# Front stage: both norms with tokens on partitions, the next image's norm between projection and convolution, double buffers

## The edit

Tokens are put on partitions: each 128x128 piece of x is turned by TensorE, the statistics of a token are taken once on VectorE along the free dimension, and both norms follow from the same mean and variance (the second norm's deviation is the square root of v (1 + 1e-5) + 1e-11). ScalarE applies scale and shift, once for xn and once for x + norm, which is now stored with tokens on partitions; GpSimd's addition is gone. The normed pieces are turned back on TensorE, and ScalarE applies gain and bias. The turns of image i + 1 stand among projection and convolution of image i on TensorE. Of the convolution, three blocks are on VectorE and one on TensorE, for the last image two and two. x, its turned form, the padded image, the convolved image and the projection's PSUM tile have two buffers. The loop over images is unrolled. In the mix stage the stored x + norm is added by one 256-column product with the identity instead of two transposing ones.

In the diff, lines that go away and are in the listing above are mostly left out.

```diff
--- before
+++ after
...
@@ -32,12 +32,25 @@
     CB = C // P
+    TB = L // P
     WP = W + 2
-    FREE = 16
-    PEB = 2
-    DVB = DB - PEB
-    XC = 2 * PEB + DVB
+    QT = 4
+    VX = 2 * DB
+    PEB = [1] * (B - 1) + [2]
+    DVMAX = DB - min(PEB)
+    FIRST = 11
+    E1, E2 = 1e-6, 1e-5
     numbers = []
+
+    def parts_to(i):
+        return sum(2 * n for n in PEB[:i])
+
+    def blocks_to(i):
+        return sum(DB - n for n in PEB[:i])
+
+    def taps_to(i):
+        return 9 * blocks_to(i)
+
     with ExitStack() as ctx:
         def sb(name, shape, dt=F32):
             return ctx.enter_context(nc.sbuf_tensor("fr_" + name, shape, dt))
...
             numbers.append(s.num)
             return s
+        x = sb("x", [P, 2, CB, L])
+        xt = sb("xt", [P, 2, TB, C])
+        xnt = sb("xnt", [P, TB, C])
+        xut = sb("xut", [P, TB, C])
         xn = sb("xn", [P, CB, L])
+        bst = sb("bst", [P, TB, 6])
+        mv = sb("mv", [P, TB, 2])
+        sd = sb("sd", [P, 2, TB])
+        rs = sb("rs", [P, 2, TB])
+        nm = sb("nm", [P, 2, TB])
+        rs1 = sb("rs1", [P, TB])
         win = sb("win", [P, CB, 2 * DI])
...
+        dconv = sb("dconv", [P, max(PEB), 9, P])
+        xpad = sb("xpad", [P, 2, DB, H + 2, WP])
+        cacc = sb("cacc", [P, DVMAX, L])
+        xco = sb("xco", [P, 2, DB, L])
         xct = sb("xct", [P, DB, L])
         sz = sb("sz", [P, DB, L])
+        xtp = ps("xtp", [P, 2, L // 2])
+        tbp = ps("tbp", [P, L // 2])
+        xip = ps("xip", [P, 2, L // 2])
         zp = ps("zp", [P, L // 2])
...
         @block.sync
...
+            x_in(1)
+            for i in range(B):
+                if i >= 2:
+                    turned_stored(i - 2)
+                if i + 2 < B:
+                    sp.wait_ge(s_xtp, QT * (i + 1))
+                    x_in(i + 2)
+                sp.wait_ge(s_xu, TB * (i + 1))
+                sp.dma_start(xu_d[i], xut[:]).then_inc(s_xust, 16)
+                sp.wait_ge(s_z, VX * (i + 1))
+                sp.dma_start(sz_d[i], sz[:]).then_inc(s_szst, 16)
+                if i >= 1:
+                    conv_stored(i - 1)
+            turned_stored(B - 2)
+            conv_stored(B - 1)
+            turned_stored(B - 1)
             sp.wait_ge(s_xust, 16 * B)
+            for k in range(2):
+                sp.wait_ge(s_xcst[k], 16 * B // 2)
             sp.wait_ge(s_xtst, 16 * B)
             sp.wait_ge(s_szst, 16 * B)
...
         @block.tensor
+            def turn(i, q):
+                n = QT * i + q
+                pe.wait_ge(s_x[i % 2], 16 * (i // 2 + 1))
+                if n >= 2:
+                    pe.wait_ge(s_xt, n - 1)
+                for t in range(2):
                     for c in range(CB):
+                        mm = pe.transpose(xtp[:, q % 2, t * C + c * P:t * C + (c + 1) * P],
+                                          x[:, i % 2, c, (2 * q + t) * P:(2 * q + t + 1) * P], ident[:])
+                mm.then_inc(s_xtp, 1)
+            def turn_back(i, u):
+                h, c = u // CB, u % CB
+                pe.wait_ge(s_xnt, TB * i + TB // 2 * (h + 1))
+                if QT * i + u > 0:
+                    pe.wait_ge(s_xn, QT * i + u)
+                for j in range(TB // 2):
+                    mm = pe.transpose(tbp[:, j * P:(j + 1) * P], xnt[:, TB // 2 * h + j, c * P:(c + 1) * P], ident[:])
+                mm.then_inc(s_tb, 1)
+            def project(i, v):
+                d, h = v // 2, v % 2
+                if d == 0:
+                    pe.wait_ge(s_xn, QT * i + CB * (h + 1))
+                if VX * i + v >= 2:
+                    pe.wait_ge(s_xi, VX * i + v - 1)
+                for c in range(CB):
+                    mm = pe.matmul(xip[:, v % 2, :], win[:, c, d * P:(d + 1) * P], halves(xn[:, c, :])[:, h, :],
+                                   start=(c == 0), stop=(c == CB - 1))
+                mm.then_inc(s_pxi, 1)
+                if VX * i + v >= 1:
+                    pe.wait_ge(s_z, VX * i + v)
+                for c in range(CB):
+                    mm = pe.matmul(zp[:], win[:, c, DI + d * P:DI + (d + 1) * P], halves(xn[:, c, :])[:, h, :],
+                                   start=(c == 0), stop=(c == CB - 1))
+                mm.then_inc(s_pz, 1)
+            def convolve(i, part, taps):
                 c, h = part // 2, part % 2
+                n = parts_to(i) + part
+                if taps[0] == 0:
+                    pe.wait_ge(s_xi, VX * i + 2 * c + 2)
+                    if n >= 2:
+                        pe.wait_ge(s_xcp, n - 1)
+                for t in taps:
                     r0 = t // 3 + h * (H // 2)
                     mm = pe.matmul(cvp[:, h, :], dconv[:, c, t, :],
+                                   xpad[:, i % 2, c, r0:r0 + H // 2, t % 3:t % 3 + W], start=(t == 0), stop=(t == 8))
+                if taps[-1] == 8:
+                    mm.then_inc(s_pcv, 1)
+            pe.wait_ge(s_id, 16)
+            for q in range(QT):
+                turn(0, q)
+            for u in range(2 * CB):
+                turn_back(0, u)
+            pe.wait_ge(s_w, 16 * 4)
+            for i in range(B):
+                more = i + 1 < B
+                for v in range(VX):
+                    project(i, v)
+                    if more and v < 2:
+                        turn(i + 1, 2 * v)
+                        turn(i + 1, 2 * v + 1)
+                if i == 0:
+                    pe.wait_ge(s_dcv, 1)
+                convolve(i, 0, range(9))
+                if more:
+                    turn_back(i + 1, 0)
+                    for r in range(3):
+                        convolve(i, 1, range(3 * r, 3 * r + 3))
+                        turn_back(i + 1, r + 1)
+                else:
+                    for part in range(1, 2 * PEB[i]):
+                        convolve(i, part, range(9))
         @block.scalar
+            def turned(i, q):
+                act.wait_ge(s_xtp, QT * i + q + 1)
+                act.activation(xt[:, i % 2, 2 * q:2 * q + 2, :], xtp[:, q % 2, :].rearrange("p (t c) -> p t c", c=C),
+                               ACT.Copy).then_inc(s_xt, 1)
+            def deviation(i):
+                act.wait_ge(s_mv, i + 1)
+                act.activation(sd[:, 0, :], mv[:, :, 1], ACT.Sqrt, bias=eps[:, 0:1])
+                act.activation(sd[:, 1, :], mv[:, :, 1], ACT.Sqrt, bias=eps[:, 1:2], scale=1.0 + E2).then_inc(s_sd, 1)
+            def normalise(i, lo, hi):
+                for t in range(lo, hi):
+                    if t == 0:
+                        act.wait_ge(s_nm, 2 * i + 1)
+                        if i > 0:
+                            act.wait_ge(s_tb, QT * i)
+                    act.activation(xnt[:, t, :], xt[:, i % 2, t, :], ACT.Identity, scale=rs[:, 1, t:t + 1],
+                                   bias=nm[:, 1, t:t + 1]).then_inc(s_xnt, 1)
+            def plus_normed(i):
+                act.wait_ge(s_nm, 2 * i + 2)
+                if i > 0:
+                    act.wait_ge(s_xust, 16 * i)
+                for t in range(TB):
+                    act.activation(xut[:, t, :], xt[:, i % 2, t, :], ACT.Identity, scale=rs1[:, t:t + 1],
+                                   bias=nm[:, 0, t:t + 1]).then_inc(s_xu, 1)
+            def affine(i, u):
+                h, c = u // CB, u % CB
+                act.wait_ge(s_tb, QT * i + u + 1)
+                act.activation(halves(xn[:, c, :])[:, h, :], tbp[:], ACT.Identity, scale=lng[:, c, 0:1],
+                               bias=lng[:, c, 1:2]).then_inc(s_xn, 1)
+            def gate(i, v):
+                if v == 0 and i > 0:
                     act.wait_ge(s_szst, 16 * i)
+                act.wait_ge(s_pz, VX * i + v + 1)
+                act.activation(halves(sz[:, v // 2, :])[:, v % 2, :], zp[:], ACT.Silu).then_inc(s_z, 1)
             def conv_out(i, part):
                 c, h = part // 2, part % 2
+                if part == 0 and i >= 2:
+                    act.wait_ge(s_xcst[i % 2], 16 * (i // 2))
+                    act.wait_ge(s_xct, DB * (i - 1))
+                act.wait_ge(s_pcv, parts_to(i) + part + 1)
+                act.activation(halves(xco[:, i % 2, c, :])[:, h, :], cvp[:, h, :], ACT.Silu,
+                               bias=bcv[:, c:c + 1]).then_inc(s_xcp, 1)
             def taps_out(i):
+                nb = DB - PEB[i]
+                for k in range(nb):
+                    c = PEB[i] + k
+                    act.wait_ge(s_tap, taps_to(i) + 8 * nb + k + 1)
+                    act.activation(xco[:, i % 2, c, :], cacc[:, k, :], ACT.Silu, bias=bcv[:, c:c + 1]).then_inc(s_xcd, 1)
+            def turn_out(i, c):
+                if c == 0:
+                    act.wait_ge(s_xcp, parts_to(i + 1))
+                    if i > 0:
+                        act.wait_ge(s_xtst, 16 * i)
+                if c == PEB[i]:
+                    act.wait_ge(s_xcd, blocks_to(i + 1))
+                act.activation(xct[:, c, :].rearrange("p (w h) -> p w h", h=H),
```

(250 more changed lines are left out.)

67 lines of the change are left out of this document (removed).

## The program it belongs to

```python
def _ln_c(v, eps=1e-6):                  # over the 256 channels
    m = jnp.mean(v, axis=1, keepdims=True); s = jnp.var(v, axis=1, keepdims=True)
    return (v - m) / jnp.sqrt(s + eps)
x = x + _L0_conv_ref(_ln_c(x), ...)      # and in it:
    xt = jnp.transpose(x, (0, 2, 3, 1)); resid = xt
    xn = _ln(xt, ln_g, ln_b)             # a second norm over the same channels, EPS = 1e-5
    xin, z = jnp.split(xn @ w_in, 2, axis=-1)        # 256 -> 512 and 512
    xc = silu(depthwise_conv3x3(xin) + b_conv)       # 512 channels, 9 taps each
    # scan along rows and along columns: xc is wanted as it is and with each image turned
    ...
    y = _ln(y, onorm_g, onorm_b) * silu(z)
    return resid + y @ w_out
```

## The kernel as it stood

| | |
|---|---|
| time, median of 3 runs | 5219.81 us (5219.43 to 5224.29) |
| the profiled execution's own time | 5217.56 us |
| its span | 5215.5 us |
| its mean granted TensorE clock | 0.922 |
| TensorE products busy | 4306.9 us (83%) |
| VectorE busy | 3758.2 us (72%) |
| ScalarE busy | 2716.9 us (52%) |
| GpSimd busy | 3097.8 us (59%) |

### Its profile

How to read it: one execution, slowest core, us unless ns; L and a number is a source line. 1 busy time by engine, 2 the same in 40 slices (tenths; PEclk the granted TensorE clock), 3 DMA queues, 4 the chain that set the end, 5 groups by cost and what they waited for, 6 DMA issues and landing times. The chain is left out here.

```text
span 5215.5 us, 76776 instructions
## 1 busy us (share of the span) xinstructions
PE 4306.9 (83%) x28956; PEld 3709.4 (71%) x28956; DVE 3758.2 (72%) x3414; ACT 2716.9 (52%) x4193; POOL 3097.8 (59%) x1491
## 2 busy tenths in 40 slices
PE   7896888888888888888888888856999975299995
PEld 4445777777777777777777777755788864299994
DVE  3554998999998999989999999965333333166663
ACT  1236656656655665665666665522444443166552
POOL 0005998899998989988899988941000000533335
PEclk8898999999999999999999999977999986699996
DMA  1225657667666666675665676552200022355553
GB/s 53 93 89 196 225 197 238 214 201 236 223 205 222 222 225 206 225 232 200 217 231 207 208 243 214 182 198 72 95 9 4 8 58 52 141 188 186 183 183 110
DMA packets 260391, 872.73 MB, mean 167 GB/s; under 512 B 28090, under 2 KB 65986, under 8 KB 251074
## 3 DMA queue, kind: packets, MB, share of 16 engines
q1 hardware_dynamic: 242418, 764.46, 43.3%
q0 software_dynamic: 17664, 104.12, 5.6%
HBM read 778.29 MB, written 90.18 MB: 167 GB/s over the span
## 5 line engine op out<-in xcount | busy, mean ns | idle before, releaser
L851 POOL TENSOR_TENSOR sc_hc<-sc_hst,sc_crow 128x1024 f32<-128x1024 f32 x640 | 1507.9, 2364 | 296.1 <-DVE sc_hst L892 272.4
L892 DVE TENSOR_TENSOR_SCAN sc_hst<-sc_da,sc_ring 128x1024 f32<-128x1024 f32 x640 | 1446.6, 2276 | 161.9 <-PE sc_ring L645 63.3
L645 PE MATMUL sc_ring<-sc_table,sc_ut 128*128 128x128 f32 x10240 | 1327.9, 285 | 91.4 <-DVE sc_hc L900 38.3
L645 PEld LDWEIGHTS sc_ring<-sc_table,sc_ut 128*128 128x128 f32 x10240 | 1260.5, 201 | 142.0 <-issue 110.0
L665 PE MATMUL sc_yps<-sc_ident,sc_hc 128*128 128x128 f32 x8192 | 1067.4, 280 | 306.9 <-POOL sc_hc L851 306.3
L665 PEld LDWEIGHTS sc_yps<-sc_ident,sc_hc 128*128 128x128 f32 x8192 | 937.5, 144 | 411.8 <-POOL sc_hc L851 362.4
L844 POOL TENSOR_TENSOR sc_dbx<-sc_dtx,sc_brow 128x1024 f32<-128x1024 f32 x384 | 909.5, 2368 | 0.1
L772 ACT ACTIVATE sc_da<-sc_dt,sc_nega 128x1024 f32<-128x1024 f32 x640 | 726.4, 1142 | 298.5 <-DVE sc_hst L892 289.3
L892 DVE TENSOR_TENSOR_SCAN sc_ring<-sc_ring,sc_dbx 128x1024 f32<-128x1024 f32 x384 | 873.9, 2276 | 8.9 <-POOL sc_dbx L844 8.5
L772 ACT ACTIVATE sc_ring<-sc_dt,sc_nega 128x1024 f32<-128x1024 f32 x384 | 427.6, 1113 | 699.8 <-DVE sc_hst L892 429.0
L900 DVE TENSOR_TENSOR sc_hc<-sc_ring,sc_crow 128x1024 f32<-128x1024 f32 x384 | 470.3, 1225 | 52.1 <-issue 25.6
(11 more groups left out here) (224 smaller groups left out, 5272.9 us busy)
## 6 DMA issues: line engine op xcount, KB each, us to landing
sc_crow<-scratch_rows SPq DMA_DIRECT2D x1024, 512.0 KB, 4.7
sc_brow<-scratch_rows SPq DMA_DIRECT2D x96, 512.0 KB, 6.0
sc_src<-scratch_xc SPq DMA_DIRECT2D x64, 512.0 KB, 5.4
scratch_sorted<-so_zero SPq DMA_DIRECT2D x40, 256.0 KB, 6.3
mo_xr<-scratch_sorted SPq DMA_DIRECT2D x40, 256.0 KB, 8.5
scratch_y<-mo_yo SPq DMA_DIRECT2D x40, 256.0 KB, 8.3
scratch_sz<-fr_sz SPq DMA_DIRECT2D x4, 2048.0 KB, 11.5
scratch_xc<-fr_xco SPq DMA_DIRECT2D x4, 2048.0 KB, 6.2
```

Source lines behind the costliest of these rows:

```text
L645: mm = pe.matmul(out[:, t * P:(t + 1) * P], ut[:, g % 2, t, :], table[:, r, t, :], start=True, stop=True)
L851: pool.tensor_tensor(hc[:, U % HCS, :], hst[:, grank(U) % HS, :], crow[:, U % CRING, :], ALU.mult).then_inc(s_hg, 1)
L892: dve.tensor_tensor_scan(ordered(out), ordered(decay), ordered(inputs), 0.0, ALU.mult, ALU.add).then_inc(s_h, 1)
```

## Measured

Faster: a run takes 3.1% less time than it did.

| | before | after |
|---|---|---|
| time, median of 4 runs each | 5219.87 us (5219.43 to 5224.29) | 5056.73 us (5055.41 to 5064.14) |
| the profiled execution's own time | 5217.56 us | 5064.14 us |
| its span | 5215.5 us | 5062.3 us |
| start of the scan | 415.2 us | 243.5 us |
| mixing stage, first load to the end | 176.1 us | 183.8 us |

The ratio is 0.9686, 95% interval 0.9673 to 0.97: 163 us less, and 1.3 us outside the range (5058 to 5112 us) on its fast side; the slowest of the four executions, the profiled one, lies inside it.

A forecast was written before the change was run, and what follows sets the result against it. TensorE's work was taken to bound the front's periods: first norm 34, three periods 158, last projection 30, convolution 31.1, end 17.5 gave 271 us for 415, 144 less; mixing at most 5 more; 5078 us, range 5058 to 5112.

The forecast's parts named there:

- That TensorE binds the new front: Front stage between images: TensorE, with less to do and going on without stops, has 50 us of work a period.
- The way the front ends: End of the front: two convolution blocks 31.1 us, then silu passes, four turns and the last store, 17.5 us.
- The rival: Front held at half clock throughout: period about 100 us, kernel about 5280 us; only chance given is slower, 0.02.
- The sum: Whole front: first norm, three periods, last projection, its convolution and the end; 271 us for 415, 144 less.
- The period: Front, from one image to the next: 52 to 53 us with waits, three periods 158 us.
- The estimate for the 32 turns: TensorE's 32 turns of 128x128 in each period of the front: 7 us.
- The 2 to 3 us set aside for waits at the single gate buffer and the table loads: Each period of the front: waits that bring TensorE's 50 us to 52 to 53 us.
- The first norm: Ahead of the first projection: one norm chain instead of two, about 34 us for the 64.
- The last projection: Front, last image: the projection with waits, 30 us.
- The mixing stage: Mixing stage: a 256-column product replaces two turns, at most 5 us more.

## Afterwards

### Why the prediction was too cautious by 21 us

The forecast was 5078 us, the measured time 5056.7. The main cause of the outcome: the front stage ends 171.7 us earlier, at 243.5 us for 415.2. Between two images TensorE was busy some 81 of 90 us before; after, it is busy 46.4 to 48.8 us and hardly waits. Undoing parts of the change shows three sources that add:

- One statistic for both norms, with tokens on partitions: 82.8 us. That is what is left with the other two undone (5147.7 us), and it includes what was not taken apart from it (more buffers, the unrolled loop, the addition on ScalarE, the order of the first loads). The first projection starts at 24.5 us and not 64, and in a period TensorE has 32 short turns where it had the products of two means, two variances and two spreads.
- A convolution block moved from TensorE to VectorE: 46.0 us by the front's end. Put back alone, the kernel took 5107.4 us for 5056.7.
- The next image's norm hidden behind this image's projection and convolution: 42.3 us by the front's end. Put behind the convolution, it made the kernel 5101.4 us.

Against these stand 7.7 us that the mixing stage gave back.

What was right:

- **That TensorE binds the new front.** The forecast was that its work would set the period, the time from one image to the next. It was busy 46.4 of 46.4 us in the second one, and a block of 15.5 us put back came out as 62 to 63 us a period.
- **The way the front ends.** Last convolution 31.07 us for 31.1, then silu, turns and store 17.4 for 17.5.
- **The rival did not come.** It was that the denser front would be held at half clock, at about 100 us a period. The granted clock was 1.00 in all three periods, where it had been 0.89 to 0.93 in the busy stretches and 0.72 at the start.

The step that failed is the size of terms in the sum, the period above all; the mechanism was right. The sum put the front's end at 271 us, 27.5 too late. In the order of their weight:

- **The period, 52 to 53 us forecast, 47.7 measured (48.8, 46.4, 47.8): 15 us over three periods.** The estimate for the 32 turns was 7 us, 0.22 each; they took 3.5, since eight turns follow each other in 0.87 us, 0.109 each. The trace before holds the same operation in its mixing stage, eight in 1.04 us in some places and in 1.97 in others: the estimate was nearer the slow figure. The 2 to 3 us set aside for waits at the single gate buffer and the table loads were 1.17 us in one period and nothing in the others. The first period is 2.4 us longer than the second because its first products still ran at about half speed.
- **The first norm, 34 us forecast, 24.5 measured: 9.5 us.** The forecast took about half of the 64 us of two norms. The old norm took 27.0 us from its first product to the first of the second norm (10.3 to 37.3), the new chain takes 18.1, and it starts at 6.4, with the identity and x loaded ahead of the weights.
- **The last projection, 30 us forecast, 27.5 measured: 2.5 us.** TensorE did not wait in it.
- **The mixing stage, at most 5 us more forecast, 7.7 measured.** This error went the other way. The step of a token block grew from 1.95 to 2.16 us; with two turning products in place of the plain one the stage took 176.1 us again and not 183.8. The plain product of 256 columns takes 0.43 us of the step, the two turning ones of 128 columns 0.22. The Trainium skill (Perfetto Trace Analysis, Transposes) says that a transposing product skips the arithmetic and should be preferred for turns, and (FP8 and Floating Point Precision, TensorE Precision Notes) that a true FP32 product goes through the array in four passes. The 0.22 against 0.43 us for the same 256 columns agrees with the first; how many passes either form takes no run here shows. So here adding a float32 tile by a plain product with the identity cost twice what adding it turned did.

These errors add to some 24 us, and the measured time is 21 below the forecast; the rest is within what the untouched stages vary by. That the time is only 1.3 us outside the range (5058 to 5112 us) says little, since the four executions took 5055.4 to 5064.1 us; the front's end was missed by far more than that.

The block moved to VectorE is a gain only where TensorE does not wait for what stands behind its taps. Moved alone in the old kernel, it made that kernel 0.23% slower (5236.9 us for 5224.8): its nine taps for each image stood on VectorE ahead of the second norm's scale, and TensorE waited 10.8 us for that scale where it had waited 5.0. In the new kernel the taps run beside the projection and the convolution, and it is a gain whether the norm is hidden (46.0 us) or stands behind the convolution (46.6 us).

The scan took 3029 to 3039 us in seven traces and the cosine transform 160 to 166, with the old front as with the new one. Differences below some 10 us between two kernels are read from a stage's own rows here, not from the time.

### To carry to other kernels

Where one engine's products are the work of a loop and the others' steps only prepare the next round, put the next round's preparation among this round's products, with double buffers; then the loop is that engine's own work. Before moving work to an idle engine, look what stands behind it in that engine's order: the same move of nine taps an image gave 46 us where nothing that TensorE waits for stood behind them, and cost 10 us of the front where a norm's scale did. When a layout change saves a chain upstream, price the reader downstream with rows of the same operation: here a float32 addition through the identity cost 0.43 us plain and 0.22 turned.

### What the runs showed of the hardware

After each gap of some 16 us in which TensorE was busy 6.4 us (granted clock 0.67, partly at the lower of its two levels, 1.2 GHz) the first group of the projection took twice its time, in the run with the norm behind the convolution:

```profile
85.09 3.57 PE L180 MATMUL fr_xip<-fr_xn,fr_win 128*128 128x512 f32 x4
88.50 1.88 PE L186 MATMUL fr_zp<-fr_xn,fr_win 128*128 128x512 f32 x4
90.22 1.88 PE L180 MATMUL fr_xip<-fr_xn,fr_win 128*128 128x512 f32 x4
```

The starts are 3.41 us apart and then 1.72. So each such gap cost some 1.7 us more behind it. In the changed kernel the same group took as long only behind the first norm (24.53 to 27.94). In its first 24.5 us eight turns took 1.94 us, where eight later took 1.04, though the recorded granted clock there is 1.00: here the durations are the better witness.

Beside GpSimd's addition one tap stood nearly still until the addition was over, in the kernel before:

```profile
212.40 1.28 DVE L341 SCALAR_TENSOR_TENSOR fr_cacc<-fr_xpad,fr_wcv,fr_cacc 128x1024 f32<-128x1024 f32 x1
212.56 5.49 POOL L298 TENSOR_TENSOR fr_xu<-fr_x,fr_u 128x2048 f32<-128x2048 f32 x1 [84.41 <-DVE fr_u L324]
213.60 5.54 DVE L341 SCALAR_TENSOR_TENSOR fr_cacc<-fr_xpad,fr_wcv,fr_cacc 128x1024 f32<-128x1024 f32 x1
```

The tap took 5.54 us for the 1.28 of the others, and ended 1.1 us after the addition. The same came in each of three images, and in the run with three blocks on VectorE in the old order (5.53 us for one tap, 1.27 and 1.28 for its neighbours). The Trainium skill (GPSIMD Engine Reference, Specifications) says that GpSimd shares its SBUF interfaces with VectorE and contends with instructions of two SBUF inputs, which these taps are; the trace agrees. The change gave the addition to ScalarE, and the slow tap went with it.
